# Filler matmuls ahead of three MLPs, and a router in another order

## What was changed

Three things are edited. `keep_clock(n)` multiplies the identity by `iota_f` into bank 7, n times, and nobody reads the result; it is called in `staggered` (12 times, then twice before each later tile of the first batch, then 6 times) and in `experts` (14 times). The broadcast of the experts' rows (was L1244) moves behind the experts' first transposes and these fillers, and ScalarE runs the first Exp of the router before the copies of these transposes. The sum over tokens is chained on VectorE across the batches, so that TensorE adds one partial sum instead of four.

```diff
+            def keep_clock(n):
+                for _ in range(n):
+                    ten.matmul(bank[7][:, 0:2 * P], ident[:, :], iota_f[:, :], start=True, stop=True)
...
@@ staggered, TensorE
+                keep_clock(12)
                 for j in range(BT + 1):
                     if j < BT:
+                        if j:
+                            keep_clock(2)
                         turn_tile(0, j)
                     if j:
                         project_tile(0, 0, j - 1)
+                keep_clock(6)
                 pairs(batch)
@@ after staggered("last"), TensorE
             pe.wait_ge(PS["last"]["dve"], LAST_BASE)
-            for b in range(NBATCH - 1):
-                for a in range(2):
-                    ten.matmul(bank[2 + a][:, 0:1], t_sum[:, b, a * P:(a + 1) * P], ones[0:TN, 0:1], start=(b == 0), stop=False)
+            for a in range(2):
+                ten.matmul(bank[2 + a][:, 0:1], t_sum[:, NBATCH - 2, a * P:(a + 1) * P], ones[0:TN, 0:1], start=True, stop=False)
...
-            ten.matmul(bank[7][0:TN, :], ones[0:1, 0:TN], row_qkv[0:1, D:3 * D], start=True, stop=True).then_inc(S["route_pe"], 1)
@@ experts, TensorE
                 turn(0)
+                keep_clock(14)
+                ten.matmul(bank[7][0:TN, :], ones[0:1, 0:TN], row_qkv[0:1, D:3 * D], start=True, stop=True).then_inc(S["route_pe"], 1)
                 pe.wait_ge(S["route"], R_TOPW)
@@ experts, ScalarE
-                turned(0)
                 for n, (at, i_, w, b_) in enumerate(((R_E1, 8, NEXP, 58), (R_E2, 16, NEXP, 58), (R_E3, 60, TOPK, 58))):
                     act.wait_ge(S["route"], at)
                     sca.activation(small[0:1, i_:i_ + w], small[0:1, i_:i_ + w], ACT.Exp, bias=small[0:1, b_:b_ + 1]).then_inc(S["route_act"], 1)
+                    if n == 0:
+                        turned(0)
@@ last pass, VectorE, batches 0 to 3 (D_STEPS of "last" from 18 to 19)
+                        if it:
+                            st.did(tt(t_sum[:, it, :], t_sum[:, it, :], t_sum[:, it - 1, :], ALU.add))
+                            st.sync(v)
+                        else:
+                            st.did(vec.memset(t_sum[:, NBATCH - 1, :], 0.0))
```

More of the change, by code:

```diff
@@ L173 @@
 H_STEPS = {"mid": 6, "last": 6, "moe": 1}
-D_STEPS = {"mid": 31, "last": 18, "moe": 21}
+D_STEPS = {"mid": 31, "last": 19, "moe": 21}
 LAST_BASE = (NBATCH - 1) * D_STEPS["last"] + BT
```

## The program it belongs to

```python
# graph part, per layer l
q, k, v = ...                      # [n, 8, 32] from layernorm(h)
agg = segment_softmax_sum(q[dst], k[src], v[src])
h = h + agg @ wo[l] + bo[l]
h = h + gelu(layernorm(h) @ w1[l] + b1[l]) @ w2[l] + b2[l]      # 256 -> 1024 -> 256
# then: x = x + h; the experts get layernorm(x) as one batch of 3125 tokens
logits = jnp.mean(x, axis=1) @ Wr + br                           # one row of 8 experts
routing_weights = softmax(logits)
scale = where(loads > capacity, capacity / loads, 1.0)
routing_weights = softmax(routing_weights * scale)
top_w, top_i = top_k(routing_weights, 2); top_w = softmax(top_w)
out = sum over the 2 chosen experts of top_w * (gelu(x @ W1[e] + b1[e]) @ W2[e] + b2[e])
out = layernorm(out + x, gamma, beta)
x = x + out
```

## The kernel as it stood

| what | us |
|---|---|
| median of 3 runs (3255.7 to 3258.63) | 3255.93 |
| the profiled execution's own time | 3249.12 |
| its span | 3247.3 |
| TensorE busy | 2237.0 (69%) |
| VectorE busy | 2452.8 (76%) |
| ScalarE busy | 1345.0 (41%) |
| GpSimd busy | 1882.3 (58%) |
| TensorE idle ahead of the first transpose of `mid`, at 1336.47 | 9.71 |
| TensorE idle ahead of the first transpose of `last`, at 2803.11 | 13.59 |
| TensorE idle ahead of L1285 in the router, at 3052.99 | 10.43 |

### Profiler output for the unedited kernel

How to read it: one execution, slowest core, us unless ns; L and a number is a source line. 1 busy time by engine, 2 the same in 40 slices (tenths; PEclk the granted TensorE clock), 3 DMA queues, 4 the chain that set the end, 5 groups by cost and what they waited for, 6 DMA issues and landing times. The chain is left out here.

```text
span 3247.3 us, 27918 instructions
## 1 busy us (share of the span) xinstructions
PE 2237.0 (69%) x7223; PEld 1513.3 (47%) x7223; DVE 2452.8 (76%) x3908; ACT 1345.0 (41%) x3939; POOL 1882.3 (58%) x2002
## 2 busy tenths in 40 slices
PE   7746665666666666799956666656666666699898
PEld 4424433343434343466633444334434343477676
DVE  5778888988888889545358888888888888555234
ACT  4434444554444454212234554454454544222222
POOL 6167777777777777312057777777777776321000
PEclk9866777767676767899977766777676776799899
DMA  5377878788777877424267888788878777432111
GB/s 153 107 203 237 244 244 245 243 244 248 245 246 243 246 244 233 110 71 102 62 193 237 244 244 244 244 244 248 245 246 244 244 244 232 103 81 56 45 32 40
DMA packets 249861, 623.46 MB, mean 192 GB/s; under 512 B 50374, under 2 KB 105893, under 8 KB 249708
## 3 DMA queue, kind: packets, MB, share of 16 engines
q0 software_dynamic: 149904, 471.38, 49.3%
q1 hardware_dynamic: 99804, 150.30, 14.7%
HBM read 526.66 MB, written 94.78 MB: 191 GB/s over the span
## 5 line engine op out<-in xcount | busy, mean ns | idle before, releaser
L847 POOL DMA_INDIRECT ring<-kv_table,stage_ix x1760 | 1673.2, 951 | 587.8 <-issue 529.7
L1141 PE MATMUL bank<-ring,hot_w 128*128 128x272 f32 x1760 | 722.8, 551 | 502.0 <-DVE ring L2194 450.4
L1128 PE MATMUL bank<-qs,hot_q 128*128 x1760 | 684.1, 530 | 364.2 <-DVE ring L2165 313.0
L1141 PEld LDWEIGHTS bank<-ring,hot_w 128*128 128x128 f32 x1760 | 425.0, 263 | 781.5 <-DVE ring L2194 607.8
L2165 DVE TENSOR_TENSOR ring<-ring,bank 128x1024 f32<-128x1024 f32 x440 | 532.7, 1211 | 278.5 <-DMA ring<-kv_table,stage_ix 251.0
L1128 PEld LDWEIGHTS bank<-qs,hot_q 128*128 128x128 f32 x1760 | 442.0, 261 | 514.0 <-issue 425.3
L2170 DVE TENSOR_REDUCE s<-ring 128x32 f32<-128x1024 f32 x440 | 532.9, 1211 | 4.3
L1380 ACT ACTIVATE hot_q<-pos_b,row_of 128x128 f32<-128x128 bf16 x880 | 301.0, 392 | 21.6 <-DVEq L2153 12.0
L2182 DVE TENSOR_TENSOR bank<-ring,bank 128x512 f32<-128x512 f32 x420 | 287.1, 684 | 0.0
L2179 DVE TENSOR_TENSOR ring<-ring,bank 128x512 f32<-128x512 f32 x420 | 283.4, 675 | 0.0
L2194 DVE TENSOR_TENSOR ring<-ring,bank 128x512 f32<-128x512 f32 x420 | 281.3, 670 | 0.0
(11 more groups left out here) (359 smaller groups left out, 2319.4 us busy)
## 6 DMA issues: line engine op xcount, KB each, us to landing
agg_d<-stage_o SPq DMA_DIRECT2D x108, 544.0 KB, 4.4
ring<-kv_table,stage_ix POOLq DMA_INDIRECT x1760, 3.8
pos_b<-rel_d SPq DMA_DIRECT2D x54, 256.0 KB, 6.0
kv_table<-ring SPq DMA_DIRECT2D x50, 224.0 KB
h_dram<-ring SPq DMA_DIRECT2D x15, 560.0 KB
ring<-h_dram SPq DMA_DIRECT2D x15, 560.0 KB
ring<-in_x_dram SPq DMA_DIRECT2D x10, 560.0 KB
ring<-kv_table SPq DMA_DIRECT2D x10, 560.0 KB
```

Of the source, the lines that this page charges most:

```text
L847: gps.indirect_dma_start(out=chunk[:, par * G + i, j, :], out_offset=None, in_=table, in_offset=bass.IndirectOffsetOnAxis(ap=stage_ix[:, p ...
L1128: mm = ten.matmul(q_bank(third, i)[:, 0:QC], hot_q[:, i % 4, a * P:(a + 1) * P], qs[:, bass.ds(t * QC + a * QC, QC)], start=(a == 0), stop ...
L1141: mm = ten.matmul(b_acc[i % 2][:, lo - OWN:MC], hot_w[:, i % 4, :], chunk[:, s, j, lo:ROW], start=(j == 0), stop=(j == QD // 2 - 1), skip_ ...
```

## Timing with the edit

About level: a run takes 0.39% less time than it did.

The changed kernel takes 3243.19 us (median of 6 runs, 3242.17 to 3244.01), the kernel before 3256.06 us in the same runs. The ratio is 0.9961 with a 95% interval of 0.9951 to 0.9972, so it is faster by about 12.9 us (9 to 16 us by the interval).

A forecast was written before the change was run, and what follows sets the result against it. Edge passes, bound by VectorE and gathers, stay untouched; TensorE sets the time in the three MLP chains. Clock about 7.5 us plus router about 4.7 us, together about 12 of 3255.9, gives 3244 us, range 3240 to 3251.

The forecast's parts named there:

- the term for the router: Router: broadcast off the path, Exp before the copies, fewer one-column matmuls, experts' up matmuls near 3052 instead of 3056.76; about 4.7 us.
- the term for the fillers: Three MLP chains: identity matmuls in TensorE's idle gaps save time in up matmuls and the transposes before them; about 7.5 us.
- the one on ScalarE: Router: first Exp and its 1.28 us table load no longer wait behind five copies; second Exp 4.3 us earlier, about 3043.
- up to 0.9: Router's token sum: dropping 12 of 36 one-column matmuls gives up to 0.9 us.
- 5.8 us for the up matmuls: First batch of each of the three MLP chains: a warm TensorE saves 1.5, 2.2 and 2.1 us in the up matmuls.
- with the identity matmuls filling those gaps TensorE should enter warm: Three MLP chains: fillers in the idle gaps bring TensorE off the 1.2 GHz level before each first batch; 1.5, 2.2, 2.1 us.
- The transposes: Before each first batch of up matmuls: transposes at 0.42 instead of 0.67 us per tile on the chain, saving about 0.7 us.
- The loss feared in `mid`: Middle pass: twelve fillers need 7 to 8 us but can start only 8 us before the first transpose; up to 1 us lost.
- The other side: Clock stays low under fillers: twelve take 10.2 us, tiles and experts delayed, no warm entry; 3263 us; slower had chance 0.03.

## Afterwards

### Why the prediction was right, and where two of its terms were not

The time was forecast at 3244 us and measured at 3243.19. That the total came out so close is luck in part: the term for the router was too small by about 2 us, and the term for the fillers was too large, by 1.3 to 3.7 us as it is read from the times or from the traces.

**The largest single cause is the order of the router.** From the start of the last down matmuls of the `last` pass to the experts' first up matmuls the kernel before took 41.46 us and the changed kernel 35.01 us: 6.45 us. The changed kernel without any filler has 34.83 us there and is faster than the kernel before by 0.20% (ratio 0.9980, 0.9971 to 0.9990), which is 6.5 us. The kernel before with the fillers alone has 41.54 us there and gains 0.14% (ratio 0.9986, 0.9977 to 0.9995), 4.6 us. On top of the order the fillers gave 6.2 us (from 0.9980 to 0.9961, which were not timed in the same runs). By the times alone, then, the two parts cannot be ranked, since their intervals overlap; the stretches of the traces rank them, with 6.45 us for the router and 3.8 us for the fillers (below).

**The router was forecast at 4.7 us and gave 6.45.** The step that was mis-sized is the one on ScalarE. The prediction let the first Exp and its 1.28 us table load come before the five copies, and put the second Exp at about 3043, 4.3 us earlier. That would be 27.7 us behind the start of the last down matmuls; it came at 25.4. The load left the path altogether: with the Exp as the next instruction it ran at 3016.87, right behind the last GELU, while ScalarE was idle, and the Exp at 3039.32 found it done. Measured against the last down matmuls' start, the second Exp moved from 31.9 to 25.4 us, by 6.5 us. The load can make up at most its own 1.28 us of the 1.75 us by which the term was too small; the rest no run splits further. Putting the copies back ahead of the first Exp alone brought the load back behind them (3040.17) and lengthened the stretch to 39.14 us, by 4.1 us; putting the broadcast back alone gave 36.42, by 1.4 us; putting the four partial sums back alone gave 35.66, by 0.65 us, of the "up to 0.9" that was forecast. The three add to 6.2 us, each from one trace, and two traces of the changed kernel differ by 0.3 us in this stretch. The copies work between two Exp without a second load in this trace; the Trainium skill says why (ScalarE: Activation LUTs, "Table sets: the hidden batching unit"): copy is among the cheap functions that stand in every table set.

**The fillers were forecast at 7.5 us and gave less: 3.8 us by the traces, 4.6 us (alone) and 6.2 us (on top of the order) by the times.** (The parts of the forecast, 5.8 us for the up matmuls and 0.7 us in each pass, come to 7.2.) The step that failed is "with the identity matmuls filling those gaps TensorE should enter warm". It did in the first trace of the changed kernel (17.10, 17.10 and 17.07 us instead of 18.57, 19.27 and 19.18) and in a second trace of the same kernel it did not once (18.79, 18.63 and 18.76). Over six traces of kernels that have the 12, the pairs and the 6 as the change has them, 4 of the 12 first batches of the two passes were warm; their mean was 18.26 us in `mid` and 18.19 us in `last`, against 18.57 and 19.27 in the trace before, and 18.57 us in the experts, against 19.18. That is 2.0 us of the 5.8 that were forecast for the up matmuls; a second trace without fillers had 19.04, 18.34 and 18.60 us, and against the mean of these two it is 1.5 us. The granted clock shows how: it is 1.00 under the last fillers and into the second transposes, in which TensorE waits 1.17, 0.24, 0.24 and 0.47 us, and then falls to 0.50 within about 1.5 us of the start of the up matmuls. It stays there for about 3.5 us where the batch took 18.4 to 18.8 us, and for nearly 7 us where it took 19.77 (first batch of `mid`, with the broadcast put back). The Trainium skill (TensorE: Matmul & The Clock Gate, "A second HAM failure mode: psum-queue depth-cycling") describes, for another kernel, a TensorE whose clock goes down and up again with short idle times between groups of matmuls. The traces agree in that the clock fell behind such waits, with the addition that the same waits did so in some executions and not in others.

That the stretch of gaps ahead of the up matmuls is the cause was tested by filling it. With one filler of 128 columns before the third and the fifth of these transposes, a whole one behind them, and three behind the router's last matmul, all 12 first batches in four traces of three kernels were warm (17.00 to 17.11 us), and with 20 fillers ahead of `last` and 8 ahead of the second transposes the kernel took 3235.66 us beside 3252.92 (ratio 0.9950, 0.9936 to 0.9963). These fillers do two things at once: they take away idle time, and they add matmuls of many columns to a stretch that has only transposes; no run tells which of the two holds the clock. The interval of this gap-filled kernel overlaps that of the changed kernel (0.9951 to 0.9972) a little; one run of the changed kernel beside it took 3244.17 us. That it is the faster one rests on this run and on the stretches of the trace.

**The transposes were forecast to save about 0.7 us in each pass.** In `mid` the stretch from the first transpose to the up matmuls fell from 18.30 to 16.66 us, more than forecast, since the projections were warm too. In `last` it went from 17.97 to 18.52 in the first trace: the twelve fillers end 4.06 us before the first transpose, the clock falls in that gap (from 1.00 to 0.50 at about 2805.2), and the two fillers behind the transpose take 1.92 us cold in front of the next tile. Over the six traces it took 17.55 to 17.60 us in four and 18.42 and 18.52 in two, 17.87 at their mean, so that the gain there was about nothing. Without the twelve and the pairs it took 17.50 us, so these brought nothing in `last` and are not shown to cost either; with 20 fillers instead of 12 and 8 instead of 6 it took 15.83 and 16.67 us. The prediction had seen that the twelve could start 11 us ahead of the transposes and last 7 to 8 us, and had not asked what the clock does in the 4 us between.

**The loss feared in `mid` did not come.** The twelve ended 0.20 us before the first transpose. In the trace with the four partial sums put back they ran right up to it, so a loss of some tenths is possible there.

**The other side was real, with other fillers.** The prediction's slow case was a clock that stays low under the fillers. With twice as many fillers of one column the clock stayed at 0.50 through 32 us of `last` in which TensorE had next to no idle time, and the kernel took 3268.48 us (ratio 1.0037, 1.0024 to 1.0051), slower than the one before. With the fillers of 256 columns the clock rose under the twelve of `last` in all six traces.

**What the traces do not account for.** The router's 6.45 us, and for the fillers, at their mean over the six traces, 1.7 us in `mid` ahead of its up matmuls, 0.1 us there in `last` and 2.0 us in the first batches (3.8 us together), come to 10.2 us. The median says 12.9, with an interval of 9 to 16 us; whether the 2.7 us between are real stays open. One trace against one trace misleads here: the first matmul behind the edges of layer 0 stood at 1312.02 us before, at 1314.83 in the changed kernel and at 1321.90 with the fillers alone, though none of the edits changes anything ahead of it. So the span fell by 6.9 us only, while the stretches above fell by 13.3.

### What to carry to other kernels

Here filler matmuls had to reach to the work that they were to warm, and to fill the small gaps ahead of it too; a clock that is high when the work starts can still fall inside it. Read the granted clock through the first microseconds of the work, in more than one trace, before the gain is believed. On ScalarE, put the first function of a new table set next in order behind the last of the old one: the load then runs while the engine waits, and the copies can follow that function, where no second load showed.

### What the runs showed that was not expected

- The table load does not wait for what its Exp waits for: 1.28 us at 3016.87, 22 us before the Exp, once nothing stood between it and the last GELU.
- A gap's length did not decide whether the experts' up matmuls kept the clock: behind 1.66 us they took 17.07 us, and behind 2.58 us (the broadcast put back) 17.07 too, but behind 1.02 us 18.76 and behind 1.61 us 20.08, which is more than the 19.18 us of the cold entry before.
- TensorE is busy by the profile, with one-column matmuls alone, and at 1.2 GHz: 10.39 us of 10.40 at 0.50.
